# A post-norm RWKV block with a ternary feed-forward on one core: the down projection in three 16-bit products, and a step whose parts stand in another order

## The chip, the core and the metric

The kernel runs on one NeuronCore of a Trainium2 chip. The core has five engines with queues of their own, which meet only through semaphores: TensorE (matmuls; PE in the profile, its weight loads PEld), VectorE (DVE), ScalarE (ACT), GpSimd (POOL) and SyncE (SP), which here only issues transfers. The metric is the device time of one execution in microseconds (us).

## What is computed

The input is x, 8 sequences of 2048 tokens with 256 channels, fp32. Cut to what matters:

```python
# attention part (RWKV)
shifted = x moved by one token
k, v    = (x*mix_k + shifted*(1-mix_k)) @ Wk, (x*mix_v + shifted*(1-mix_v)) @ Wv
r       = sigmoid((x*mix_r + shifted*(1-mix_r)) @ Wr)
rwkv    = wkv(k, v)          # a recurrence over the tokens, with a running maximum
x1      = layernorm(x + (r * rwkv) @ Wo)
# feed-forward part
h   = layer_norm(x1, ln1) @ ternary(w1).T + b1         # 256 -> 1024
h   = layer_norm(gelu(h), ln2) @ ternary(w2).T + b2    # 1024 -> 256
out = layernorm(x1 + h)
```

ternary(w) rounds w / mean(|w|) to -1, 0 or 1 and scales back.

## The kernel before

**Tiles and steps.** The 16384 tokens are 32 blocks of TOK = 512 tokens (4 per sequence); a block's tokens are also seen as Q = 4 groups of 128, its 256 channels as KC = 2 halves, the 1024 hidden channels as FC = 8 chunks. Each engine has a function `step(i, j)` (j = i mod 4), and `steps` calls it for i = 0 to 35: 0 to 4 unrolled, then a loop, then the last ones unrolled. `here(i - 3)` is true while block i - 3 exists. A step works on five blocks at once: the k, v and r projections and the recurrence of block i, the output projection and first norm of block i - 1, the up projection and GELU of block i - 2, the down projection of block i - 3, the last norm and store of block i - 4. Nothing plans the order: each engine's order is the one in which its `step` lists the calls, and an instruction waits by `wait_ge` on the semaphores that other engines count up.

**TensorE's step.** `kvr(i, 0)` (K, V and R of channel half 0; each in a bank of its own of `kvr_ps`: 0, 1, 2), `down(i-3, 0, 2)` (token groups 0 and 1), `square_rows(i-3)` (column sums of GELU squared, into bank 2 of `up_ps`), `kvr(i, 1)`, `sums(i-3)` (these sums turned to one per token), `down(i-3, 2, Q)`, `turn_h(i-2)` (transposes the normed rows), `att(i-1)` (output projection), `up(i-2)` (8 chunks, each of 2 x 2 matmuls: ternary w1 in bf16 times h as a bf16 part and an fp16 rest). Chunk f of `up` writes bank f mod 3 of `up_ps` and waits from f = 3 on for the GELU of chunk f - 3. K of half 1 waits for `dlt_done` of half 0, V for `v_done`, R for `tr_done`. `down` computes `u.T @ w2c` in fp32; u is the GELU's output (128 x 8 x 512), w2c the ternary w2 times ln2's gain, centred, with a column of ones for the row sum. Its groups alternate between the two banks of `row_ps`, so group q waits for `copy_down(q-2)`, and `att` for `copy_down` 2 and 3.

**ScalarE's step.** `squares` (two halves of u), `values(i, 0)` (copy of V, tanh of R), `copy_down` 0, `z_end(i-4)`, `copy_down` 1, `copy_rows`, `values(i, 1)`, a table load, `weights(i)` (two clamps of the whole dlt, L426 and L427, then the exponential, L429), `copy_sums`, `copy_down` 2, `ln_den(i)`, `copy_down` 3, `high_h(i-2)` (h to bf16), a table load, `gates(i)` (L463 to L468: persistence, then gamma), `gelus(i-2)`.

**VectorE's step.** `wkv_a(i, 0)` (scan with running maximum, L561, and dlt, L564), `z_part(i-4)` (L661, with the statistics, L665 and L670), `stream(i-2)` (L651), `wkv_a(i, 1)`, `mix(i+1)` (the three mixed inputs of the next block, L620), `density(i)` (L570, waits for the exponential), `steps_of_v(i)` (L577), `gate_arg(i)` (L582, waits for `ln_den`), `low_h(i-2)` (L626), `residual(i-1)` (L634 to L645), `wkv_c(i)` (L589 to L612, ends in `rwkv_done`).

**GpSimd's step.** `diffs(i+1)` (L776), `rs_ln3(i-4)`, `rs_ln2(i-3)` (waits for `sums_done` and all of `copy_down`), `rs_ln1(i-1)`, `norm_h(i-1)` (L797). In step 2 it also centres w2 (`centre_w2`, L843). SP issues, per step, the loads of channel-major and token-major x and the store of the block that `z_end` finished, in this order and each behind its wait.

## Time and profile before

| | |
|---|---|
| time, median of 3 runs | 1370.65 us (1370.15 to 1370.86) |
| profiled execution: time, span | 1372.81 us, 1371.0 us |
| busy: PE, PEld, DVE, ACT, POOL | 1255.5, 805.5, 952.4, 880.7, 475.6 us |
| mean granted TensorE clock | 0.977 of full |
| moved by DMA | 54.06 MB, 39 GB/s over the span |

The span runs from the first to the last instruction of one profiled execution; the times in the trace count from its start. Busy shares are of that span. The rows further down are from this one execution. A row of a timeline may merge equal instructions that follow each other (x12); its duration then runs from the first start to the last end. The recorded end of a matmul lies behind the start of the next one, since they are pipelined: what one costs is read from start to start.

### The profile page before, as it was taken

To read this page: it belongs to the slowest core of one execution; us is meant where nothing else is said; L and a number is where in the kernel's file an instruction comes from. 1 tells how busy PE (TensorE), PEld (TensorE's weight loads), DVE (VectorE), ACT (ScalarE), POOL (GpSimd) and SP (SyncE) were. 2 spreads that over 40 slices of the span, in tenths; PEclk is the share of its full clock that TensorE was granted. 3 is DMA by queue.
4 is the path that set the end of the run, shared out by engine and by line. 5 is a ranking of instruction groups with operands and counts; after the bars stand their busy time and mean duration, and the time that the engine had idled before them with its cause. 6 is when DMAs were issued, how large, how long until landed. Compare 5 with 4: busy or idle time off the path is not lost.

```text
span 1371.0 us, 17286 instructions
## 1 busy us (share of the span) xinstructions
PE 1255.5 (92%) x5442; PEld 805.5 (59%) x5442; DVE 952.4 (69%) x1627; ACT 880.7 (64%) x1175; POOL 475.6 (35%) x693
## 2 busy tenths in 40 slices
PE   5458999999999999999999999999999999999995
PEld 2234656665565666556566655656665565666653
DVE  6784777767787766778776677877667787765530
ACT  3463776666677666667766666776666677666553
POOL 3034432234443323444322344432234443222431
PEclk9678999999999999999999999999999999999998
DMA  7001011111101111110111111011111100000000
GB/s 249 0 1 62 10 38 48 46 47 47 44 7 42 46 46 46 46 44 3 44 46 46 46 46 41 6 45 46 46 46 46 40 6 30 32 16 16 17 16 31
DMA packets 47025, 54.06 MB, mean 39 GB/s; under 512 B 3601, under 2 KB 38545, under 8 KB 46993
## 3 DMA queue, kind: packets, MB, share of 16 engines
q1 hardware_dynamic: 46992, 53.66, 12.8%
q8 instruction: 17, 0.28, 0.1%
q14 instruction: 16, 0.12, 0.0%
HBM read 36.88 MB, written 16.78 MB: 39 GB/s over the span
## 4 chain that ended last, share of the span: by engine, by line
PE 57%; ACT 25%; issue 9%; DVE 6%; ACTq 0%; POOL 0%; POOLq 0%; DVEq 0%
PE kvr_ps L276 23%; PE row_ps L345 18%; PE up_ps L327 6%; PE up_ps L329 5%; ACT e L429 4%; PE up_ps L305 4%; DVE hist L570 3%; ACT L526 3%; ACT dlt L468 3%; ACT L540 3%; ACT hT_hi L436 2%; ACT e L426 2%; ACT hist L463 2%; ACT e L427 2%; ACT u L459 1%
## 5 line engine op out<-in xcount | busy, mean ns | idle before, releaser
L345 PE MATMUL row_ps<-w2c,u 128*128 128x257 f32 x2048 | 460.3, 382 | 4.6 <-ACT u L459 2.3
L345 PEld LDWEIGHTS row_ps<-w2c,u 128*128 128x128 f32 x2048 | 386.1, 190 | 74.8 <-issue 16.5
L276 PE MATMUL kvr_ps<-mixed,wkvr 128*128 128x512 f32 x768 | 350.8, 607 | 45.7 <-DVE dlt L564 35.9
L276 PEld LDWEIGHTS kvr_ps<-mixed,wkvr 128*128 128x128 f32 x768 | 146.1, 194 | 234.1 <-issue 182.3
L327 PE MATMUL up_ps<-hT_hi,w_tern 128*128 128x512 bf16 x512 | 195.7, 382 | 43.4 <-ACT u L459 42.1
L561 DVE TENSOR_TENSOR_SCAN hist<-td,hist,kvr_ps 128x512 f32<-128x512 f32 x64 | 82.0, 1282 | 214.4 <-PE kvr_ps L276 214.2
L808 POOL TENSOR_SCALAR rs<-proj 128x4 f32<-128x4 f32 x32 | 25.5, 798 | 590.5 <-ACT proj L475 590.5
L329 PE MATMUL up_ps<-hT_lo,w_tern 128*128 128x512 f16 x512 | 195.3, 381 | 0.0
L459 ACT ACTIVATE u<-up_ps,b1f 128x512 f32<-128x512 f32 x256 | 168.3, 682 | 33.9 <-PE up_ps L329 33.7
L570 DVE TENSOR_TENSOR_SCAN hist<-e,hist 128x512 f32<-128x512 f32 x64 | 78.7, 1271 | 107.3 <-ACT e L429 107.3
L620 DVE SCALAR_TENSOR_TENSOR mixed<-diff,tcol,xT 128x512 f32<-128x512 f32 x192 | 129.8, 745 | 0.1
L475 ACT ACTIVATE proj<-row_ps 128x257 f32<-128x257 f32 x128 | 47.9, 374 | 113.8 <-PE row_ps L345 113.6
L482 ACT ACTIVATE usq<-u 128x2048 f32<-128x2048 f32 x64 | 118.8, 1904 | 1.5
L327 PEld LDWEIGHTS up_ps<-hT_hi,w_tern 128*128 128x128 bf16 x512 | 50.3, 98 | 113.0 <-ACT u L459 56.4
L297 PE MATMUL row_ps<-wo,rwkv 128*128 128x256 f32 x512 | 115.8, 379 | 0.0
L418 ACT ACTIVATE vh<-kvr_ps 128x512 f32<-128x512 f32 x64 | 37.6, 587 | 117.9 <-PE kvr_ps L276 117.9
L487 ACT ACTIVATE z_tok<-z_tok,rs 128x256 f32<-128x256 f32 x128 | 66.3, 589 | 58.9 <-POOL rs L833 58.9
L661 DVE SCALAR_TENSOR_TENSOR z_tok<-proj,rs,x1c 128x256 f32<-128x256 f32 x128 | 85.8, 729 | 25.7 <-POOL rs L821 25.7
L297 PEld LDWEIGHTS row_ps<-wo,rwkv 128*128 128x128 f32 x512 | 94.9, 190 | 12.0 <-issue 0.5
L329 PEld LDWEIGHTS up_ps<-hT_lo,w_tern 128*128 128x128 bf16 x512 | 50.4, 98 | 57.4 <-issue 1.4
L440 ACT ACTIVATE hist<-hist 128x1024 f32<-128x1024 f32 x32 | 33.9, 1060 | 76.9 <-DVE hist L570 76.9
L787 POOL TENSOR_TENSOR rs<-rs,nhalf 128x8 f32<-128x8 f32 x32 | 78.7, 2460 | 2.7
(106 smaller groups left out, 1638.7 us busy)
## 6 DMA issues: line engine op xcount, KB each, us to landing
x_tok<-in_hidden SPq DMA_DIRECT2D x32, 512.0 KB, 3.5
out<-z_tok SPq DMA_DIRECT2D x32, 512.0 KB, 3.3
xT<-in_hidden_by_channel SPq DMA_DIRECT2D x48, 256.5 KB, 4.3
xT<-in_hidden_by_channel SPq DMA_DIRECT2D x16, 256.0 KB, 3.8
u<-in_L_ffn_w SPq DMA_DIRECT2D x1, 1024.0 KB, 7.9
usq<-in_L_ffn_w SPq DMA_DIRECT2D x1, 1024.0 KB, 10.4
wkvr<-in_L_attn_Wk SPq DMA_DIRECT2D x1, 256.0 KB, 2.9
wkvr<-in_L_attn_Wv SPq DMA_DIRECT2D x1, 256.0 KB, 3.2
```

Of the source, the lines that this page charges most:

```text
L276: m = pe.matmul(kvr_ps[:, w, :], wkvr[:, w, c, h * P:(h + 1) * P], mixed[:, w, c, :], start=(c == 0), stop=(c == KC - 1))
L297: m = pe.matmul(row_ps[:, g, q * H:(q + 1) * H], rwkv[:, c, t], wo[:, c, :], start=(c == 0), stop=(c == KC - 1))
L327: pe.matmul(up_ps[:, f % UP, :], w1_tern[:, c, f * P:(f + 1) * P], hT_hi[:, c, :], start=(c == 0), stop=False)
L329: m = pe.matmul(up_ps[:, f % UP, :], w1_tern[:, c, f * P:(f + 1) * P], hT_lo[:, c, :], start=False, stop=(c == KC - 1))
L345: m = pe.matmul(row_ps[:, q % 2, 0:H + 1], u[:, f, t], w2c[:, f, :], start=(f == 0), stop=(f == FC - 1))
L459: act.activation(u[:, f, :], up_ps[:, f % UP, :], ACT.Gelu, bias=b1f[:, f:f + 1]).then_inc(u_done, 1)
L482: act.activation(usq[:, f, :], u[:, f, :], ACT.Square).then_inc(usq_done, 1)
L561: v.tensor_tensor_scan(hist[:, h, MX, 1:TOK + 1], td[:, h:h + 1].broadcast_to([P, TOK]), k, hist[:, h, MX, 0:1], ALU.add, ALU.max).then_in ...
L570: v.tensor_tensor_scan(hist[:, h, DEN, 1:TOK + 1], e1[:, h, :], e2[:, h, :], hist[:, h, DEN, 0:1], ALU.mult, ALU.add).then_inc(den_done, 1)
L620: v.scalar_tensor_tensor(out=mixed[:, w, c, :], in0=diff[:, c, :], scalar=tcol[:, 2 + w, c:c + 1], in1=xT[:, j, c, 0:TOK], op0=ALU.mult, o ...
L661: v.scalar_tensor_tensor(out=z_tok[:, q, :], in0=proj[:, q, 0:H], scalar=rs2[:, 6, q:q + 1], in1=x1c[:, j, q, :], op0=ALU.mult, op1=ALU.ad ...
L787: g.tensor_tensor(rs1[:, 2:4, :], rs1[:, 0:2, :], nhalf[:], ALU.pow).then_inc(rs1_done, 1)
```

## The change

**Arithmetic.** u is split into `u_hi` (bf16, by ScalarE: `high_u`, two halves) and `u_lo = u - u_hi` (fp16, by VectorE: `low_u`, two halves). w2 is split once into `w2_hi` (fp16) and `w2_lo` (fp16 rest). `down` adds three products, u_hi w2_hi, u_hi w2_lo and u_lo w2_hi, in place of one fp32 matmul. Group 0 waits for `low_u`'s first half at chunk 0 and its second at chunk 4.

**Banks.** The column sums of the squares go to bank 1 of `kvr_ps` (V's), the row sums to bank 0 (K's), no longer to `up_ps`. So `square_rows` waits for `v_done`, `sums` for `dlt_done`, and the next block's K for `sums_done`, its V for `sq_copied`.

**Order.** TensorE: both halves of `kvr` first, then down 0 and 1, `turn_h`, down 2 and 3, `att`, then `up` in three pieces with `square_rows` and `sums` between them. ScalarE: the clamps go half by half behind `values`; the squares, `z_end`, `copy_rows` and `copy_sums` move behind the exponential; `gates` is cut into `persists` and `gammas`. VectorE: `low_u` of block i - 3 (second half) between the two scans, `z_part` and `stream` behind the second, the mix of the next block's K ahead of `gate_arg` and of its V and R behind `low_h` (for the first three blocks all of `mix` stays behind the second scan), `wkv_c` ahead of `residual`, `low_u` of block i - 2 (first half) last. In the first steps the casts of w2 are added.

The diff, cut to its core (what only threads semaphores or renames is left out):

```diff
-SQ_BANK = 2
+SUM_BANK, SQ_BANK = 0, 1
...
-        w2c = sb("w2c", [P, FC, H + 1])
+        w2_hi = sb("w2_hi", [P, FC, H + 1], F16)
+        w2_lo = sb("w2_lo", [P, FC, H], F16)
...
+        u_hi = sb("u_hi", [P, FC, TOK], BF16)
+        u_lo = sb("u_lo", [P, FC, TOK], F16)
...
         @block.tensor
             def kvr(i, h):
...
+                    if h == 0 and w == SUM_BANK and here(i - 4):
+                        pe.wait_ge(sums_done, i - 3)
+                    if h == 0 and w == SQ_BANK and here(i - 4):
+                        pe.wait_ge(sq_copied, i - 3)
...
             def square_rows(i):
                 pe.wait_ge(usq_done, 2 * (i + 1))
+                if here(i + 3):
+                    pe.wait_ge(v_done, KC * (i + 4))
...
             def sums(i):
                 pe.wait_ge(sq_copied, i + 1)
+                if here(i + 3):
+                    pe.wait_ge(dlt_done, KC * (i + 4))
...
             def down(i, q0, q1):
...
                     for f in range(FC):
-                        m = pe.matmul(row_ps[:, q % 2, 0:H + 1], u[:, f, t], w2c[:, f, :],
-                                      start=(f == 0), stop=(f == FC - 1))
+                        if q == 0 and f % (FC // 2) == 0:
+                            pe.wait_ge(lo_done, 2 * i + f // (FC // 2) + 1)
+                        pe.matmul(row_ps[:, q % 2, 0:H + 1], u_hi[:, f, t], w2_hi[:, f, :],
+                                  start=(f == 0), stop=False)
+                        pe.matmul(row_ps[:, q % 2, 0:H], u_hi[:, f, t], w2_lo[:, f, :],
+                                  start=False, stop=False)
+                        m = pe.matmul(row_ps[:, q % 2, 0:H + 1], u_lo[:, f, t], w2_hi[:, f, :],
+                                      start=False, stop=(f == FC - 1))
...
             def step(i, j):
                 if here(i):
                     kvr(i, 0)
-                if here(i - 3):
...
-                    down(i - 3, 0, 2)
-                    square_rows(i - 3)
-                if here(i):
                     kvr(i, 1)
...
                 if here(i - 3):
-                    sums(i - 3)
-                    down(i - 3, 2, Q)
...
+                    down(i - 3, 0, 2)
                 if here(i - 2):
...
                     turn_h(i - 2)
+                if here(i - 3):
+                    down(i - 3, 2, Q)
                 if here(i - 1):
...
                     att(i - 1)
...
                 if here(i - 2):
-                    up(i - 2)
+                    up(i - 2, 0, 3)
+                if here(i - 3):
+                    square_rows(i - 3)
+                if here(i - 2):
+                    up(i - 2, 3, 6)
+                if here(i - 3):
+                    sums(i - 3)
+                if here(i - 2):
+                    up(i - 2, 6, FC)
...
         @block.scalar
+            def clamps(i, h):
+                n = KC * i + h
+                act.wait_ge(dlt_done, n + 1)
+                if later(i):
+                    act.wait_ge(rwkv_done, i)
+                act.activation(e1[:, h, :], dlt[:, h, :], ACT.Relu).then_inc(relu_done, 1)
+                act.activation(e2[:, h, :], dlt[:, h, :], ACT.Relu, scale=-1.0).then_inc(relu_done, 1)
...
+            def high_u(i, part):
+                f = slice(part * FC // 2, (part + 1) * FC // 2)
+                if later(i):
+                    act.wait_ge(down_ready, Q * i)
+                act.wait_ge(u_done, FC * i + FC // 2 * (part + 1))
+                act.activation(u_hi[:, f, :], u[:, f, :], ACT.Copy).then_inc(hi_done, 1)
...
             def step(i, j):
-                if here(i - 3):
-                    squares(i - 3, 0)
-                    squares(i - 3, 1)
                 if here(i):
                     values(i, j, 0)
...
                 if here(i):
+                    clamps(i, 0)
                     values(i, j, 1)
+                    clamps(i, 1)
                     act.preload_act_table_set("natural_log_exp_and_others")
                     weights(i)
                 if here(i - 3):
-                    copy_sums(i - 3)
-                    copy_down(i - 3, 2)
+                    copy_down(i - 3, 0)
...
+                    squares(i - 3, 0)
+                    copy_down(i - 3, 1)
                 if here(i):
                     ln_den(i)
...
+                    act.preload_act_table_set("gelu_and_others")
                 if here(i - 2):
...
                     high_h(i - 2)
-                if here(i):
-                    act.preload_act_table_set("gelu_and_others")
-                    gates(i)
+                if here(i - 3):
+                    copy_down(i - 3, 2)
+                if here(i):
+                    persists(i)
+                if here(i - 3):
+                    copy_down(i - 3, 3)
+                if here(i):
+                    gammas(i)
+                if here(i - 3):
+                    squares(i - 3, 1)
+                if here(i - 4):
+                    z_end(i - 4)
...
-                    gelus(i - 2)
+                    gelus(i - 2, 0, 3)
+                if here(i - 3):
+                    copy_rows(i - 3)
+                if here(i - 2):
+                    gelus(i - 2, 3, 5)
+                    high_u(i - 2, 0)
+                    gelus(i - 2, 5, 6)
+                if here(i - 3):
+                    copy_sums(i - 3)
+                if here(i - 2):
+                    gelus(i - 2, 6, FC)
+                    high_u(i - 2, 1)
+                if at(i, 2):
+                    act.wait_ge(w2_centred, 1)
+                    act.activation(w2_hi[:, :, 0:H], w2_full, ACT.Copy).then_inc(w2_hi_done, 1)
...
         @block.vector
+            def low_u(i, part):
+                f = slice(part * FC // 2, (part + 1) * FC // 2)
+                v.wait_ge(hi_done, 2 * i + part + 1)
+                v.tensor_tensor(u_lo[:, f, :], u[:, f, :], u_hi[:, f, :], ALU.subtract).then_inc(lo_done, 1)
...
             def step(i, j):
+                early = isinstance(i, int) and i < 3
                 if here(i):
                     wkv_a(i, 0)
...
+                if at(i, 3):
+                    v.wait_ge(w2_hi_done, 1)
+                    v.tensor_tensor(w2_lo[:], w2_full, w2_hi[:, :, 0:H], ALU.subtract).then_inc(w2_done, 1)
+                if here(i - 3):
+                    low_u(i - 3, 1)
+                if here(i):
+                    wkv_a(i, 1)
+                if early:
+                    mix(i + 1, (j + 1) % JT, 0, 3)
...
                 if here(i - 4):
                     z_part(i - 4, j)
                 if here(i - 2) and not at(i, 2):
                     stream(i - 2, (j - 2) % JT)
-                if here(i):
-                    wkv_a(i, 1)
-                if here(i + 1):
-                    mix(i + 1, (j + 1) % JT)
+                if here(i - 4):
+                    z_stats(i - 4)
                 if here(i):
                     density(i)
                     steps_of_v(i, j)
+                if here(i + 1) and not early:
+                    mix(i + 1, (j + 1) % JT, 0, 1)
+                if here(i):
                     gate_arg(i)
                 if here(i - 2):
                     low_h(i - 2)
+                if here(i + 1) and not early:
+                    mix(i + 1, (j + 1) % JT, 1, 3)
+                if here(i):
+                    wkv_c(i, j)
                 if here(i - 1):
                     residual(i - 1, (j - 1) % JT)
...
-                if here(i):
-                    wkv_c(i, j)
+                if here(i - 2):
+                    low_u(i - 2, 0)
```

## Rows read from the trace of the kernel before

**Rows 1.** Busy time by stretch: us, busy (count) per engine, granted clock, DMA.

```profile
158.84:1239.30 1080.46, 1041.23 (x4538) 670.04 (x4537) 793.29 (x1358) 731.69 (x973) 393.04 (x568) 1.00 0.13 38
...
679.07:719.09 40.02, 38.57 (x170) 24.83 (x169) 29.26 (x51) 27.11 (x37) 14.47 (x21) 1.00 0.14 39
...
104.75:109.83 5.08, 5.08 (x43) 2.32 (x43) 4.05 (x7) 1.30 (x2) 2.01 (x2) 0.50 0.18 54
```

**Rows 2.** TensorE's own waits, 158.84 to 1239.30: total us, times, longest.

```profile
PE up_ps L327 <- ACT u L459: 39.2, 27, 1.5
```

**Rows 3.** Timeline of TensorE in one step: start, us, what.

```profile
679.07 5.31 PE L276 MATMUL kvr_ps<-mixed,wkvr 128*128 128x512 f32 x12
...
684.22 7.12 PE L345 MATMUL row_ps<-w2c,u 128*128 128x257 f32 x32
...
691.27 1.92 PE L305 MATMUL up_ps<-usq,ones 128*32 128x512 f32 x16
...
698.38 0.95 PE L312 MATMUL up_ps<-ones,sqrow 128*128 128x1 f32 x8
...
707.10 3.62 PE L297 MATMUL row_ps<-wo,rwkv 128*128 128x256 f32 x16
```

**Rows 4.** Timeline of TensorE, 16-bit matmuls in the head and in the step.

```profile
104.75 0.16 PE L373 MATMUL up_ps<-b_hi,w_tern 128*128 128x1 bf16 x1 [4.85 <-DVE const_row L700]
...
105.58 0.17 PE L374 MATMUL up_ps<-b_lo,w_tern 128*128 128x1 f16 x1
...
710.55 0.38 PE L327 MATMUL up_ps<-hT_hi,w_tern 128*128 128x512 bf16 x1
...
712.93 0.38 PE L329 MATMUL up_ps<-hT_lo,w_tern 128*128 128x512 f16 x1
```

**Rows 5.** Timeline of ScalarE, in the step and at the end.

```profile
679.99 3.71 ACT L482 ACTIVATE usq<-u 128x2048 f32<-128x2048 f32 x2
...
714.03 2.49 ACT L459 ACTIVATE u<-up_ps,b1f 128x512 f32<-128x512 f32 x4
...
1356.24 0.39 ACT L475 ACTIVATE proj<-row_ps 128x257 f32<-128x257 f32 x1 [3.09 <-PE row_ps L345]
```

**Rows 6.** ScalarE by line in that step: count, busy us, mean ns, idle before.

```profile
L487 ACT ACTIVATE z_tok<-z_tok,rs 128x256 f32<-128x256 f32 x4 | 2.1, 589 | 1.7 <-POOL rs L833 1.7
...
L429 ACT ACTIVATE e<-e 128x2048 f32<-128x2048 f32 x1 | 1.9, 1911 | 0.0
...
L475 ACT ACTIVATE proj<-row_ps 128x257 f32<-128x257 f32 x4 | 1.5, 373 | 2.9 <-PE row_ps L345 2.9
...
L526 ACT ACT_TABLE_LOAD x1 | 1.3, 1283 | 0.0
...
L465 ACT ACTIVATE hist<-hist 128x1024 f32<-128x1024 f32 x1 | 1.1, 1063 | 0.0
```

**Rows 7.** Timeline of VectorE, head, step and step 31.

```profile
80.38 2.36 DVE L695 TENSOR_TENSOR w_tern<-u 128x2048 bf16<-128x2048 f32 x1
...
681.07 1.28 DVE L561 TENSOR_TENSOR_SCAN hist<-td,hist,kvr_ps 128x512 f32<-128x512 f32 x1 [0.95 <-PE kvr_ps L276]
...
683.06 2.78 DVE L661 SCALAR_TENSOR_TENSOR z_tok<-proj,rs,x1c 128x256 f32<-128x256 f32 x4
...
687.60 1.64 DVE L651 SCALAR_TENSOR_TENSOR x1c<-x_tok,rs,const_row 128x256 f32<-128x256 f32 x4
...
704.47 2.46 DVE L570 TENSOR_TENSOR_SCAN hist<-e,hist 128x512 f32<-128x512 f32 x2 [3.28 <-ACT e L429]
...
1243.20 1.67 DVE L661 SCALAR_TENSOR_TENSOR z_tok<-proj,rs,x1c 128x256 f32<-128x256 f32 x4
```

**Rows 8.** Timeline of GpSimd, step 2 and the step.

```profile
116.23 5.88 POOL L843 TENSOR_TENSOR w2c<-w2c,z_tok 128x256 f32<-128x256 f32 x8
...
682.48 1.90 POOL L776 TENSOR_TENSOR diff<-xT 128x1024 f32<-128x1024 f32 x1
```

**Rows 9.** The page, costliest groups: a 16-bit weight load.

```profile
L327 PEld LDWEIGHTS up_ps<-hT_hi,w_tern 128*128 128x128 bf16 x512 | 50.3, 98 | 113.0 <-ACT u L459 56.4
```

More of the change, by code:

```diff
@@ L310, in sums, with up @@
                 pe.wait_ge(sq_copied, i + 1)
+                if here(i + 3):
+                    pe.wait_ge(dlt_done, KC * (i + 4))
                 for q in range(Q):
-                    m = pe.matmul(up_ps[:, SQ_BANK, q:q + 1], sqrow[:, q * P:(q + 1) * P], ones[:, 0:1],
+                    m = pe.matmul(kvr_ps[:, SUM_BANK, q:q + 1], sqrow[:, q * P:(q + 1) * P], ones[:, 0:1],
                                   start=True, stop=True)
                 m.then_inc(sums_ready, 1)
-            def up(i):
-                for f in range(FC):
+            def up(i, f0, f1):
+                for f in range(f0, f1):
                     if f >= UP:
                         pe.wait_ge(u_done, FC * i + f - UP + 1)
-                    if f == SQ_BANK and at(i, 0):
+                    if f == 2 and at(i, 0):
                         pe.wait_ge(b1_done, 1)
-                    if f == SQ_BANK and here(i - 1):
-                        pe.wait_ge(sums_done, i)
                     for c in range(KC):
@@ L445, in copy_rows @@
                     act.wait_ge(sums_ready, i)
[L446 removed]
+                act.activation(sqrow[:], kvr_ps[:, SQ_BANK, :], ACT.Copy).then_inc(sq_copied, 1)
             def copy_sums(i):
@@ L451, in copy_sums, with gelus, persists @@
                     act.wait_ge(rs2_done, i)
-                act.activation(sq_tok[:], up_ps[:, SQ_BANK, 0:Q], ACT.Copy, scale=1.0 / 32).then_inc(sums_done, 1)
-            def gelus(i):
+                act.activation(sq_tok[:], kvr_ps[:, SUM_BANK, 0:Q], ACT.Copy, scale=1.0 / 32).then_inc(sums_done, 1)
+            def gelus(i, f0, f1):
                 if later(i):
-                    act.wait_ge(down_ready, Q * i)
-                for f in range(FC):
+                    act.wait_ge(lo_done, 2 * i)
+                for f in range(f0, f1):
                     act.wait_ge(up_ready, FC * i + f + 1)
                     act.activation(u[:, f, :], up_ps[:, f % UP, :], ACT.Gelu, bias=b1f[:, f:f + 1]).then_inc(u_done, 1)
-            def gates(i):
+            def persists(i):
                 act.wait_ge(garg_done, i + 1)
@@ L466, in gates, with gammas @@
                                bias=0.5, scale=0.5).then_inc(persist_done, 1)
+            def gammas(i):
+                act.wait_ge(garg_done, i + 1)
                 for h in range(KC):
@@ L515, in step @@
                     weight_abs()
-                if here(i - 3):
-                    copy_down(i - 3, 0)
-                if here(i - 4):
-                    z_end(i - 4)
-                if here(i - 3):
-                    copy_down(i - 3, 1)
-                    copy_rows(i - 3)
                 if here(i):
+                    clamps(i, 0)
                     values(i, j, 1)
-                if here(i):
+                    clamps(i, 1)
                     act.preload_act_table_set("natural_log_exp_and_others")
@@ L612, in wkv_c, with mix @@
                     v.tensor_copy(hist[:, :, :, 0], hist[:, :, :, TOK]).then_inc(carried, 1)
-            def mix(i, j):
+            def mix(i, j, w0, w1):
                 v.wait_ge(diff_done, i + 1)
-                for w in range(3):
+                for w in range(w0, w1):
                     if later(i):
@@ L753, in _ @@
             v.wait_ge(carried, 1)
-            mix(0, 0)
+            mix(0, 0, 0, 3)
             steps(step, v)
```

38 lines of the change are left out of this document (17 added, 21 removed).

## The prediction

> **What bounds the kernel now.** Read first the busy time by stretch, then TensorE's own waits, then one step on each engine. 27 of the 32 steps are alike and take 1080.46 us, 40.02 each; 158.84 us lie before them and 131.70 behind [rows 1]. In one of them TensorE is busy 38.57 of 40.02 us at full granted clock, VectorE 29.26, ScalarE 27.11, GpSimd 14.47. TensorE's only wait there is one for a GELU, 39.2 us over the 27 steps, 1.45 each [rows 2]. So TensorE bounds the step, and what it sheds comes back, until another engine or a round trip between engines is as long.
>
> **Down projection on TensorE.** Every fp32 matmul is two records. 32 of them (two token blocks) start at 684.22 and the next work at 691.27: 7.05 us, 0.220 per record, 14.1 per step for both calls [rows 3]. The new form has 4 x 8 x 3 = 96 matmuls of 256 or 257 columns in 16 bits. No row of before has that size. The nearest are the up projection's of 512 columns in 16 bits, 12 of them from 710.55 to 712.93, 0.216 apart, of which half is 0.108; and the bias columns, 32 pairs of a 128x128 load and a matmul of one column between 104.75 and 105.58, 0.027 apart [rows 4]. So a 16-bit load is no limit beside 257 columns. I take 0.110: 96 x 0.110 = 10.5, **3.6 us less per step**, and TensorE is busy 35.0. Below it 0.107 bounds (257 columns at 2.4 GHz), above it 0.220, a record of the old form.
>
> **What the other engines get.** ScalarE: two casts of u, 128x2048 each, which nothing of before does; two squares of that size, one right behind the other, take 3.71 from start to end [rows 5], and the next instruction starts a little before that end: 1.8 each, +3.6. Two clamps of 1024 become four of 512 (a row of 1024-wide passes has 1.06 [rows 6], four GELUs of 512 take 2.49 [rows 5]): +0.2. About 31 in all. VectorE: two subtractions of 128x2048 with two SBUF inputs and a 16-bit result. The one at 80.38 (fp32 inputs, bf16 result) took 2.36 [rows 7]: +4.7, 34 in all. Below it bounds half of that, if the 16-bit input helped; above it 2.36 and a wait for one whole GpSimd instruction of 1.90 [rows 8]. GpSimd gets nothing new, but its rs_ln2 waits for the row sums, which move to the step's end. On SP's queue the store of an output block is ahead of the next column load; z_end moves to 27 us into the step, and that load has two steps more before it is asked for. The moved waits of kvr on `sums_done` and `sq_copied` are costed below. The three compute engines now lie within 4 us of each other, so busy sums no longer decide, and the step has to be laid out.
>
> **The step laid out.** t = 0 where kvr(i, 0) starts; durations from [rows 3 to 7].
> kvr takes 5.15 per half, both now at the head: to 10.3. K of half 0 is scanned from 2.0 (679.07 to 681.07), its dlt ends at 4.0, low_u's second half at 6.4. K of half 1 arrives at 7.15, its dlt ends at 9.15. z_part (1.7 alone, 2.8 with GpSimd beside it), stream 1.6 and the statistics 1.8 end between 14.3 and 15.4.
> ScalarE: V and R of half 0, their copies and two clamps end before 8. R of half 1 at 10.5, Tanh 0.6, two clamps 1.1, table 1.3, Exp 1.9: 15.4. VectorE's density 2.5: 17.9. Meanwhile ScalarE does copy_down 0, a square and copy_down 1 (2.4, hidden under density). Ln 1.1, table 1.3, high_h 1.2, copy_down 2 (0.4): 21.9.
> TensorE: down 0 and 1 to 15.6, turn_h 0.9, down 2 and 3 to 21.7; copy_down 0 (15.7) and 1 (17.8) are there before they are asked for. att's first half waits for copy_down 2, its second for copy_down 3, which is queued behind `persists`, which waits for gate_arg (VectorE: steps_of_v 19.1, the mix of K, new at this place, 20.5, gate_arg 21.6). Two passes of 1.0 from 21.8, then the copy: 24.3. att stalls some 0.8 and ends at 26.0.
> ScalarE goes on with no gap: gammas 1.2 (25.4), square 1.8, z_end 2.0 (29.2), three GELUs 1.9, copy_rows 0.6, two GELUs 1.3, high_u 1.8, GELU 0.6, copy_sums 0.1: **35.7**. The next K, which goes to the bank of the sums, waits for that last copy.
> TensorE from 26.0: up 0 to 2 (2.6), square_rows 1.85, up 3 to 5 (2.6), sums 0.8, up 6 and 7 (1.7): **35.6**. Up 3 at 30.5 finds the first GELU done (29.9): the present 1.45 goes.
> VectorE: low_h 23.1, mix of V and R 25.7, wkv_c (two scans, three passes of 1024) 32.1, residual 3.1, low_u's first half 2.4 (high_u ended at 34.9): **37.6**, against the next scan at 35.7 + 2.0.
> GpSimd: rs_ln2, rs_ln1 and norm_h end near 13 of the next step; turn_h asks at 15.6.
> Three loops close within 0.2 of each other at 35.7. I take **36.0**, with 0.3 for hand-overs that add up: 4.0 less than now. Below it 34.7 bounds, TensorE's work with no wait; above it 38, each of four joins half a microsecond worse.
>
> **The port of VectorE and GpSimd.** z_part's four instructions take 2.78 where GpSimd's diff of 1.90 starts just ahead of them, and 1.67 where it doesn't [rows 7, 8]. low_u also has two SBUF inputs. Its halves run at -0.8 to 1.7 and 4.0 to 6.4, on top of rs_ln2 and rs_ln1, and so push norm_h and diff onto z_part, stream and the statistics behind 9.15. Laid out with one such hit they end at 15.4, just as Exp does; a second hit is rival A.
> The Trainium skill, "SBUF — State Buffer", section "Who interferes with whom", states that a VectorE instruction with two SBUF inputs contends with a GpSimd instruction that reads SBUF, and that the later one is blocked for the whole of the earlier. By that rule the 1.1 us is a wait and low_u brings two more holds per step; the trace's two rows agree with it, and none shows low_u itself.
>
> **Head.** Two moves count. The clamps of half 0 leave the path ahead of Exp (some 1 less in steps 1 and 2). `residual` (3.1) stands behind wkv_c (6.4): in step 1 that delays the next scan, net 0.2 of both, and in step 2 the row constants come after wkv_c and residual, so bias_cols and up(0) go from 104.75 to about 113.5. GpSimd's centring of w2 (5.88 from 116.23 [rows 8]) slides with them, longer by low_u's hold, to about 129. ScalarE's cast of w2 (1.8) has values(3, 0) queued behind it; VectorE subtracts (2.4), then low_u, then scans half 1 at about 136. Exp ends near 142, as in a step that began at 126.7; step 4 starts at 162.7, against 158.84: **+4**. Bounds: 0, and +9 if TensorE, idle longer, runs these steps at its lower clock, as at 104.75 after 4.85 us without work (granted 0.50, 1.2 GHz [rows 1]).
>
> **Tail.** Step 31: 36.0. Step 32 has no kvr: down waits for low_u until 5.6, end 28.7. Step 33 has no att: 25.4. Step 34: down ends at 14.9, but the second square is queued behind copy_down 3, and square_rows, copy, sums and copy follow in series, to 21.5; before, they ran under down. Then the closing stretch, 14.4 from the end of the last copy_down (1356.24 + 0.39) to the span's end [rows 5]: 35.9. Together 126.0 against 131.7: **-5.7**.
>
> **Sum**, on the profiled execution: span 1371.0 - 27 x 4.0 + 4 - 5.7 = 1261.3, and 1263.1 with the 1.8 around the span. That execution took 1372.81, 2.16 above the median of the three runs; so the median comes to **1261**.
>
> **Rivals.**
> A. The port, at z_part and stream: density starts 0.9 behind Exp, and as ScalarE has no gap from Ln on, all of the step is late. 1261 + 27 x 0.9 = 1285. For it: the margin is nil. Against it: with no hit 1 us is spare. 0.20.
> B. The joins: copy_down 3 behind `persists` behind gate_arg, or copy_sums behind high_u, with a partner later than laid out. 37.6 to 39.8 per step, 1304 to 1364, say 1325. 0.11.
> C. ScalarE's and VectorE's chains are shorter than laid out and TensorE's work alone bounds: 34.9, so 1231. Against it: ScalarE's chain has no gap to give. 0.08.
> D. Slower: 257 columns do not cover a load. A matmul would then take the 0.110 and a load's recorded 0.098 [rows 9], 20 us per step, TensorE 44.5 busy and 45 with its stalls: 1370 + 27 x 5 = 1505. It decides from (40.0 - 24.5) / 96 = 0.16 per matmul on. Against it: pairs 0.027 apart [rows 4]. 0.04.
> E. No change: the chains fill all that TensorE gives up, 40.0 again. 0.02.
>
> **How the numbers follow.** The forecast has 0.55; its own range is 1245 to 1277 (35.5 to 36.5 per step, head and tail by 2). The range holds A, the upper third of C and all of the forecast, which with a little of B makes 8 in 10: 1240 to 1300. About 0.2% is what a measurement of this kernel tells from no change. Faster 0.94, same 0.02, slower 0.04.
>
> **What would show it.** Right: steps 36.0 apart; 0.110 between down's matmuls; TensorE busy 35 per step, no wait for a GELU, short ones for copy_down ahead of att and for copy_sums ahead of K; ScalarE with no idle time from Ln to copy_sums; low_u 2.4; up(0) after 113. Wrong: matmuls over 0.12 apart; density released by VectorE's own work, not by Exp (A); K or att waiting over 1 us (B).

## The result

The changed kernel takes **1263.96 us** (median of four runs, 1262.99 to 1268.84) against 1370.4 (1368.77 to 1370.86) for the kernel before, measured beside it: a ratio of 0.923, with an interval of 0.921 to 0.926. Faster, by 7.7%; forecast were 1261 and a range of 1240 to 1300. The profiled execution has a span of 1261.2 us, where the working came to 1261.3. That the two agree to a tenth is partly luck: of the three stretches in the table below, two came out shorter than forecast and the third longer by as much.

The page of the changed kernel, busy time of the engines, the chain that ended last (the work followed back from the last instruction, at each step to what released it) by engine, and the group of a weight load of `down`:

```profile
PE 1155.0 (92%) x6466; PEld 713.0 (57%) x6466; DVE 1076.2 (85%) x1692; ACT 983.4 (78%) x1304; POOL 522.9 (41%) x693
...
PE 53%; ACT 19%; issue 13%; DVE 6%; POOL 3%; ACTq 0%; DVEq 0%; POOLq 0%
...
L355 PEld LDWEIGHTS row_ps<-w_hi,u_hi 128*128 128x128 bf16 x1024 | 99.5, 97 | 33.9 <-issue 13.2
```

TensorE is busy 1155 us in place of 1255.5, but VectorE has risen by 124, ScalarE by 103 and GpSimd by 47; of the chain 53% is TensorE's and 19% ScalarE's. The recorded weight load of 97 ns is as long as in [rows 9] and hidden behind 257 columns.

The changed kernel, busy time by stretch (us, then busy time and count of PE, PEld, DVE, ACT and POOL, granted clock, DMA share, GB/s). In order: head, the 27 like steps, one of them, the tail, and two pieces of the tail:

```profile
0.00:160.43 160.43, 97.29 (x410) 55.09 (x411) 118.53 (x160) 88.56 (x118) 32.93 (x44) 0.84 0.21 67
160.43:1126.56 966.13, 957.79 (x5401) 592.00 (x5401) 891.96 (x1411) 816.51 (x1081) 442.17 (x567) 1.00 0.14 42
625.65:661.45 35.80, 35.48 (x202) 21.96 (x201) 32.87 (x53) 30.22 (x41) 17.53 (x21) 1.00 0.15 44
1126.56:1261.20 134.64, 99.93 (x657) 65.93 (x656) 65.73 (x123) 78.30 (x107) 47.77 (x82) 0.91 0.06 20
1226.00:1230.00 4.00, 2.63 (x15) 1.99 (x16) 3.73 (x8) 0.28 (x1) 1.40 (x1) 0.74 0.00 0
1241.00:1247.00 6.00, 4.59 (x24) 2.13 (x16) 0.00 (x0) 2.49 (x6) 0.32 (x2) 0.55 0.25 87
```

| | before | forecast | after |
|---|---|---|---|
| head, to the start of step 4 | 158.84 | 162.7 | 160.43 |
| each of 27 steps | 40.02 | 36.0 (laid out: 35.7) | 35.78 |
| tail, from step 31 on | 131.70 | 126.0 | 134.64 |

966.13 / 27 = 35.78, against 40.02 in [rows 1]. The steps gave 6.5 more than forecast (27 x 0.24, since 4.0 was taken off 40.02) and the head cost 2.3 less; the tail cost 8.6 more: it did not gain 5.7, it lost 2.9.

TensorE's own waits in the 27 steps, where [rows 2] had a wait for a GELU (total us, times, longest):

```profile
PE row_ps L305 <- ACT proj L500: 8.3, 27, 0.3
```

The wait for a GELU is gone, and this is the stall laid out ahead of `att`'s second half. One step on TensorE (start, us, what; t = 0 is 625.65):

```profile
625.65 10.56 PE L284 MATMUL kvr_ps<-mixed,wkvr 128*128 128x512 f32 x24
636.05 0.27 PE L355 MATMUL row_ps<-w_hi,u_hi 128*128 128x257 f16 x1
...
641.35 1.04 PE L294 MATMUL up_ps<-ident,hn 128*128 128x128 f32 x8
...
647.60 1.99 PE L305 MATMUL row_ps<-wo,rwkv 128*128 128x256 f32 x8
649.91 1.99 PE L305 MATMUL row_ps<-wo,rwkv 128*128 128x256 f32 x8 [0.32 <-ACT proj L500]
651.74 0.38 PE L337 MATMUL up_ps<-hT_hi,w_tern 128*128 128x512 bf16 x1
...
661.45 0.67 PE L284 MATMUL kvr_ps<-mixed,wkvr 128*128 128x512 f32 x1
```

48 matmuls of `down` from 636.05 to 641.35 are 0.1104 each; the other 48, from 642.23 to 647.60, take 5.37 with what follows them, so that the four groups cost 10.7 per step, against 14.1 in the form of [rows 3]. The two halves of `att` start 2.31 apart; where neither waits they take 3.46 to 3.56 together (3.46 in the kernel before, 3.56 in the run with the copy between, below), 1.73 to 1.78 each, so the stall is 0.5 to 0.6, of which the row shows 0.32 as idle (the recorded end of a matmul lies behind the start of what may follow).

The same step on ScalarE, the instructions ahead of that copy and the last copy of the step (some left out between):

```profile
639.20 1.91 ACT L451 ACTIVATE e<-e 128x2048 f32<-128x2048 f32 x1
...
643.63 1.06 ACT L462 ACTIVATE hist<-hist 128x1024 f32<-128x1024 f32 x1 [0.18 <-DVE hist L618]
...
647.43 1.07 ACT L485 ACTIVATE hist<-dlt 128x1024 f32<-128x1024 f32 x1
648.52 1.06 ACT L487 ACTIVATE hist<-hist 128x1024 f32<-128x1024 f32 x1
649.49 0.37 ACT L500 ACTIVATE proj<-row_ps 128x257 f32<-128x257 f32 x1
...
661.17 0.17 ACT L474 ACTIVATE sq_tok<-kvr_ps 128x4 f32<-128x4 f32 x1
```

From Ln at 643.63 there is next to no idle time up to the copy of the fourth group, L500 at 649.49, which is queued behind both passes of `persists` (L485, L487). `att`'s second half starts 0.42 after the start of that copy. The layout against this step: Exp starts at 13.6 (laid out 13.5), VectorE's density at 15.5 (15.4), the last copy of `down` starts at 23.8 and is done at 24.2 (24.3), `att` ends at 26.1 (26.0), `copy_sums` is done at 35.7 (35.7), `low_u`'s first half at 37.4 (37.6).

The instructions of that step that meet at the port, on VectorE's timeline:

```profile
629.74 2.28 DVE L680 TENSOR_TENSOR u_lo<-u,u_hi 128x2048 f16<-128x2048 f32 x1
...
634.81 1.67 DVE L714 SCALAR_TENSOR_TENSOR z_tok<-proj,rs,x1c 128x256 f32<-128x256 f32 x4
636.39 1.97 DVE L704 SCALAR_TENSOR_TENSOR x1c<-x_tok,rs,const_row 128x256 f32<-128x256 f32 x4
...
641.14 2.46 DVE L618 TENSOR_TENSOR_SCAN hist<-e,hist 128x512 f32<-128x512 f32 x2 [0.94 <-ACT e L451]
```

And on GpSimd's, with the last occurrence of the same operation at the end of the kernel:

```profile
629.75 2.41 POOL L891 TENSOR_SCALAR rs<-rs,wmean 128x4 f32<-128x4 f32 x1 [0.22 <-POOL rs L888]
...
635.27 3.89 POOL L867 TENSOR_SCALAR hn<-x_tok,rs 128x256 f32<-128x256 f32 x4 [0.29 <-POOL rs L859]
...
1249.36 0.26 POOL L891 TENSOR_SCALAR rs<-rs,wmean 128x4 f32<-128x4 f32 x1 [0.22 <-POOL rs L888]
```

`low_u` takes 2.28 (2.36 was taken), and `z_part` (L714) takes 1.67, as without GpSimd in [rows 7], although `norm_h` (L867) runs beside it. This time GpSimd pays: its operation of four elements at L891 takes 2.41 while `low_u`'s second half runs, and 0.26 undisturbed at 1249.36; L878, of four elements too, takes 1.56 beside the first half and 0.20 at 1246.68; `norm_h` takes 3.89, and 2.19 at 117.50 in the head. Density is released by Exp, not by VectorE's own work.

### The profile page after: what moved, and what is told of

Its sections match the earlier page's. It is cut to its first block, busy times and chain, and to the rows that moved or that the text cites. A ratio compares the mean times of both kernels' runs of the same rounds, so it can differ in the third digit from the quotient of the medians.

```text
span 1261.2 us, 19765 instructions
## 1 busy us (share of the span) xinstructions
PE 1155.0 (92%) x6466; PEld 713.0 (57%) x6466; DVE 1076.2 (85%) x1692; ACT 983.4 (78%) x1304; POOL 522.9 (41%) x693
## 3 DMA queue, kind: packets, MB, share of 16 engines
q1 hardware_dynamic: 46992, 53.66, 13.6%
## 4 chain that ended last, share of the span: by engine, by line
PE 53%; ACT 19%; issue 13%; DVE 6%; POOL 3%; ACTq 0%; DVEq 0%; POOLq 0%
PE kvr_ps L284 24%; PE up_ps L337 8%; PE up_ps L339 8%; PE row_ps L305 5%; PE kvr_ps L315 5%; ACT e L451 5%; DVE hist L618 3%; ACT hT_hi L458 3%; ACT L559 3%; ACT hist L485 2%; PE kvr_ps L324 2%; ACT proj L500 1%; ACT e L446 1%; ACT e L447 1%; POOL hn L867 1%
## 5 line engine op out<-in xcount | busy, mean ns | idle before, releaser
L355 PE MATMUL row_ps<-w_hi,u_hi 128*128 128x257 f16 x1024 | 282.5, 276 | 12.4 <-DVE u_lo L680 11.6
L878 POOL TENSOR_SCALAR rs<-proj 128x4 f32<-128x4 f32 x32 | 47.7, 1492 | 573.7 <-ACT sq_tok L474 573.7
L359 PE MATMUL row_ps<-w_hi,u_lo 128*128 128x257 f16 x1024 | 280.1, 274 | 0.0
L357 PE MATMUL row_ps<-w_lo,u_hi 128*128 128x256 f16 x1024 | 278.2, 272 | 0.0
L481 ACT ACTIVATE u<-up_ps,b1f 128x512 f32<-128x512 f32 x256 | 163.5, 686 | 28.7 <-PE up_ps L339 27.7
L680 DVE TENSOR_TENSOR u_lo<-u,u_hi 128x2048 f16<-128x2048 f32 x64 | 146.3, 2286 | 31.5 <-ACT u_hi L507 31.5
L507 ACT ACTIVATE u_hi<-u 128x2048 bf16<-128x2048 f32 x64 | 122.0, 1906 | 2.9
L867 POOL TENSOR_SCALAR hn<-x_tok,rs 128x256 f32<-128x256 f32 x128 | 115.3, 912 | 9.0 <-POOL rs L859 9.0
L355 PEld LDWEIGHTS row_ps<-w_hi,u_hi 128*128 128x128 bf16 x1024 | 99.5, 97 | 33.9 <-issue 13.2
L357 PEld LDWEIGHTS row_ps<-w_lo,u_hi 128*128 128x128 bf16 x1024 | 101.4, 99 | 22.2 <-issue 9.6
L359 PEld LDWEIGHTS row_ps<-w_hi,u_lo 128*128 128x128 f16 x1024 | 98.7, 96 | 15.3
L618 DVE TENSOR_TENSOR_SCAN hist<-e,hist 128x512 f32<-128x512 f32 x64 | 78.7, 1270 | 30.2 <-ACT e L451 30.2
```

The source lines that it names most:

```text
L355: pe.matmul(row_ps[:, q % 2, 0:H + 1], u_hi[:, f, t], w2_hi[:, f, :], start=(f == 0), stop=False)
L357: pe.matmul(row_ps[:, q % 2, 0:H], u_hi[:, f, t], w2_lo[:, f, :], start=False, stop=False)
L359: m = pe.matmul(row_ps[:, q % 2, 0:H + 1], u_lo[:, f, t], w2_hi[:, f, :], start=False, stop=(f == FC - 1))
L481: act.activation(u[:, f, :], up_ps[:, f % UP, :], ACT.Gelu, bias=b1f[:, f:f + 1]).then_inc(u_done, 1)
L507: act.activation(u_hi[:, f, :], u[:, f, :], ACT.Copy).then_inc(hi_done, 1)
L680: v.tensor_tensor(u_lo[:, f, :], u[:, f, :], u_hi[:, f, :], ALU.subtract).then_inc(lo_done, 1)
```

## The experiments

All are ratios to the kernel before, run beside it. The changed kernel's 0.923 (0.921 to 0.926) is what to hold them against.

| | median us | ratio (interval) | step 4 starts | each step | tail |
|---|---|---|---|---|---|
| changed kernel | 1263.96 | 0.923 (0.921 to 0.926) | 160.4 | 35.78 | 134.6 |
| two products | 1280.4 | 0.937 (0.933 to 0.940) | 160.8 | 36.52, mean | 129.1 |
| order alone | 1323.9 | 0.966 (0.964 to 0.968) | 160.4 | 38.21 | 130.5 |
| arithmetic alone | 1441.0 | 1.051 (1.050 to 1.053) | 166.3 | 41.6 to 42.8 | |
| no low part | 1251.3 | 0.913 (0.912 to 0.915) | 158.0 | 35.78 | 125.2 |
| copy between | 1248.4 | 0.912 (0.910 to 0.913) | 161.4 | 35.20 | 133.5 |
| head | 1257.2 | 0.918 (0.916 to 0.919) | 157.1 | 35.78 | 132.9 |
| tail | 1260.0 | 0.921 (0.919 to 0.923) | 160.8 | 35.78 | 129.3 |
| all three | 1235.7 | 0.901 (0.900 to 0.902) | 154.7 | 35.21 | 128.8 |
| two products, copy between | 1278.6 | 0.932 (0.929 to 0.935) | 165.7 | 36.27, mean | 131.6 |

### Is it the order or the arithmetic?

**Order alone:** the new banks and orders, with `down` in fp32 as before; no `high_u`, no `low_u`, and the waits on them replaced by waits for the GELU and for `down`.

```diff
-                        pe.matmul(row_ps[:, q % 2, 0:H + 1], u_hi[:, f, t], w2_hi[:, f, :],
-                                  start=(f == 0), stop=False)
...
+                        m = pe.matmul(row_ps[:, q % 2, 0:H + 1], u[:, f, t], w2c[:, f, :],
+                                      start=(f == 0), stop=(f == FC - 1))
```

> The new order and banks with the old fp32 down projection, no casts and no subtraction of u. Theory 1 (TensorE's work, 35.15 - 10.6 + 14.1 = 38.65 us, is then longer than the loop over copy_down 3, and the 1.45 us GELU wait is gone through the order): 38.7 us per step, about 1337 us. Theory 2 (the order only makes room for the casts and gains nothing alone): 40.0 us per step, about 1370 us.

**Arithmetic alone:** the kernel before with the three products; `high_u` (both halves) behind the last GELU, `low_u` (both) behind the first scan of the next step.

```diff
                     gelus(i - 2)
+                    high_u(i - 2, 0)
+                    high_u(i - 2, 1)
...
+                if here(i - 3):
+                    low_u(i - 3, 0)
+                    low_u(i - 3, 1)
```

> The three 16-bit products in the old order and the old bank; both casts of u behind the last GELU, both subtractions behind the first scan and dlt of the next step. Theory 1 (down then waits some 2.4 us for the low part, the squares and all of ScalarE behind them are 3.6 us later, and the 1.45 us GELU wait stays or grows): 39.2 us per step, about 1350 us. Theory 2 (the 16-bit products give their 3.5 us in any order): 36.5 us per step, about 1275 us.

The order alone gives 1.81 per step (38.21, expected 38.7), and TensorE has no wait left in its 27 steps (busy 1031.76 of 1031.76):

```profile
160.41:1192.17 1031.76, 1031.76 (x4538) 672.28 (x4537) 761.46 (x1356) 739.71 (x1027) 291.73 (x568) 1.00 0.13 40
```

The arithmetic alone makes the kernel 5.1% slower. TensorE's own waits in its steps 5 to 29 (207 to 1250, 25 steps):

```profile
PE row_ps L349 <- DVE u_lo L654: 70.4, 49, 2.3
PE up_ps L331 <- ACT u L467: 41.5, 24, 1.7
PE row_ps L301 <- ACT proj L483: 27.4, 25, 1.1
```

Two waits per step for `low_u`, 2.8 together; the wait for a GELU is still there, 1.7; and a new one of 1.1 for a copy ahead of `att`. About one step in four takes 42.5 to 42.8 in place of 41.6: in them the granted clock also falls behind the wait for `low_u` (0.90 over the 16.85 us from 290.95, which take 15.6 in the others). With the squares and the copies queued behind them, two casts in a row put back all of ScalarE's step, whose copy of V comes at 257.34:

```profile
250.14 3.70 ACT L490 ACTIVATE u_hi<-u 128x2048 bf16<-128x2048 f32 x2
253.74 3.70 ACT L497 ACTIVATE usq<-u 128x2048 f32<-128x2048 f32 x2
```

The direction was expected, the size was not: 41.6 and more against 39.2. Only the wait for the low part had been priced, not what else is queued behind the casts. So neither part is worth its forecast without the other: one frees 3 us of TensorE that the old order can't use, and the other makes room for it.

### Which loop sets the step?

Three loops were laid out at 35.6 to 35.7, and a run that shortens one leaves the others.

**Two products:** the product with `w2_lo` is left out (so w2's fp16 rest doesn't count). TensorE has 32 matmuls less per step.

```diff
-                        pe.matmul(row_ps[:, q % 2, 0:H], u_hi[:, f, t], w2_lo[:, f, :],
-                                  start=False, stop=False)
```

> The changed kernel with the product u_hi x w2_lo left out, so the low part of w2 is missing from the output; TensorE has 3.5 us less work per step, all else is as in the changed kernel. Theory 1 (the step closes over a loop that holds no down matmul: kvr 10.4 us, then ScalarE and VectorE up to copy_down 3 at 24.2 us, then the second half of att, up, square_rows and sums, 11.5 us): no change against the changed kernel, 35.7 to 35.8 us per step, about 1264 us, with TensorE's wait for copy_down 3 longer or ahead of both halves of att. Theory 2 (TensorE's work alone bounds): 32.3 us per step, about 1170 us.

**No low part:** `low_u` is left out, and the third product reads `u_hi` in place of `u_lo` (so u's rest is lost). TensorE has as much to do and waits for `high_u` where it waited for `low_u`; VectorE has 4.6 us less.

```diff
-                        m = pe.matmul(row_ps[:, q % 2, 0:H + 1], u_lo[:, f, t], w2_hi[:, f, :],
+                        m = pe.matmul(row_ps[:, q % 2, 0:H + 1], u_hi[:, f, t], w2_hi[:, f, :],
...
-                    low_u(i - 3, 1)
...
-                    low_u(i - 2, 0)
```

> The changed kernel without VectorE's subtractions of u: the third product reads u_hi in place of u_lo, so the output counts the high part twice and lacks the low one. VectorE has 4.6 us less per step and the port it shares with GpSimd is held twice less. Theory 1 (loop over copy_down 3, in which VectorE has only density, steps_of_v, one mix and gate_arg): 35.6 to 35.8 us per step, about 1262 us. Theory 2 (VectorE, busy 32.9 of 35.8 us, or its port bounds the step): 1 to 3 us less per step, 1180 to 1237 us.

**Copy between:** the fourth copy of `down` moves ahead of the second pass of `persists`; where there is no block to gate, it stays in its place.

```diff
                 act.activation(hist[:, :, PERSIST, 1:TOK + 1], dlt[:], ACT.Tanh, scale=-0.5).then_inc(per_done, 1)
+                if here(i - 3):
+                    copy_down(i - 3, 3)
...
-                if here(i - 3):
+                elif here(i - 3):
                     copy_down(i - 3, 3)
```

> The changed kernel with copy_down 3 put between the two passes of persists. Theory 1 (the loop over copy_down 3 sets the step; the copy is then done about 0.9 us earlier and the second half of att no longer waits; next is ScalarE's own chain, which has some 0.5 us idle per step between Ln and copy_sums): 35.3 us per step, about 1252 us. Theory 2 (another loop, through VectorE or ScalarE, is just as long): 35.8, about 1264 us.

Without `low_u` the steps stay at 35.78 to the hundredth: VectorE's load and the port set nothing there. The 11.9 us of its shorter span come from the ends, 2.4 from the head and 9.4 from the tail. With a third of `down` gone, the steps that run at the full granted clock still take 35.80, so TensorE's work sets nothing either. In total this kernel is 16 us slower than the changed one, which neither theory had; the last section shows why. With the copy moved by one pass the step is 0.58 shorter and TensorE never waits:

```profile
161.40:1111.91 950.51, 950.50 (x5401) 594.33 (x5401) 888.54 (x1411) 810.42 (x1081) 450.12 (x567) 1.00 0.14 43
```

So the changed kernel's step is the round trip over that copy: `kvr`, Exp, density, Ln, gate_arg, `persists` and the copy to 24.26, where `att`'s second half starts, then 11.54 of TensorE's work to the next K. And right below it, 0.58 away, lies TensorE's own work, 35.20.

**Two products and copy between**, the two edits above together, to see whether a third loop follows:

> Two products (u_hi x w2_lo left out of the output) and copy_down 3 between the passes of persists: TensorE has 3.5 us less work per step and the loop over copy_down 3 is about 0.9 us shorter. Theory 1 (the next loop is ScalarE's own chain, from the Tanh of R to copy_sums, which in the changed kernel has 0.48 us idle in 35.8): 35.2 to 35.4 us in a step at full clock, and, as in the kernel with two products alone, about 1.1 more in steps in which TensorE's clock falls while it waits. Theory 2 (with TensorE and the loop over copy_down 3 out of the way no loop is near): below 34 us per step.

At the full clock its steps take 35.18 to 35.28, though TensorE has 3.5 us less to do. In place of the fourth copy the third is waited for (TensorE's own waits, 200 to 1100):

```profile
PE row_ps L305 <- ACT proj L500: 53.6, 25, 2.2
PE row_ps L355 <- ACT proj L500: 19.8, 25, 0.8
```

The third copy ends at 21.9 in the layout, `att`'s first half starts at 21.9 in this trace too, and 13.3 us of TensorE's work follow: 35.2, the same as TensorE's whole work in copy between. The time was expected, but for ScalarE's chain up to `copy_sums`, and not for this copy. Taking more from TensorE gives nothing at this order. In total this kernel is 30 us slower than copy between: its 27 steps are 28.8 longer, by the steps at the lower clock, and its head 4.3.

### The head and the tail

**Head:** `residual` and the constants go ahead of `wkv_c` in the first three steps.

```diff
-                if here(i):
+                if here(i) and not early:
                     wkv_c(i, j)
                 if here(i - 1):
                     residual(i - 1, (j - 1) % JT)
...
+                if here(i) and early:
+                    wkv_c(i, j)
```

> The changed kernel with residual ahead of wkv_c in the first three steps, as before the change. Theory 1 (in step 2 the row constants stand behind wkv_c, so bias_cols and up(0) come 6.8 us late, and all behind them): bias columns at about 104.5 in place of 111.5, step 4 starts at about 155 in place of 160.4, about 1258 us. Theory 2 (GpSimd's centring of w2, slowed at the port, sets step 3 whatever stands ahead): step 4 at 159 to 160, about 1263 us.

**Tail:** in steps 32 to 34 ScalarE does both squares first and `copy_rows` and `copy_sums` behind the second copy of `down`, and TensorE does `square_rows` and `sums` ahead of `turn_h`.

```diff
+                last = isinstance(i, int) and i >= NT
+                if last and here(i - 3):
+                    square_rows(i - 3)
+                    sums(i - 3)
                 if here(i - 2):
...
                     turn_h(i - 2)
...
+                if here(i - 3) and last:
+                    squares(i - 3, 0)
+                    squares(i - 3, 1)
```

> The changed kernel with both squares first, and square_rows and sums behind down 0 and 1, in steps 32 to 34, where no block is left to project. Theory 1 (the late sums make norm_h late, so turn_h waits 2.25 us in steps 32 and 33, and in step 34 squares, sums and copies stand in series behind down): 1.4 us less in each of steps 32 and 33 and 4.4 less in step 34, about 1257 us. Theory 2 (the tail is long because down waits for low_u, 5.4 us in each of these steps): less than 2 us gained.

**All three:** copy between, head and tail together.

> The three edits together: copy_down 3 between the passes of persists, the old order of residual and wkv_c in the first three steps, the early sums in the last ones. Theory 1: the gains add up, 12 + 6 + 7, about 1239 us. Theory 2 (no gain in the steady steps): about 1251 us.

Head: the bias columns start at 104.38 instead of 111.51, 7.1 earlier, but step 4 starts only 3.3 earlier, at 157.10, between the two expectations. GpSimd's chain from rs_ln1 to the end of w2's centring now starts beside `wkv_c`, most of whose instructions have two SBUF inputs, and its `norm_h` meets `low_u`'s first half. It takes 107.36 to 123.37, 16.0 us, against 12.7 in the changed kernel (114.50 to 127.23). In the changed kernel:

```profile
114.50 0.19 POOL L853 TENSOR_SCALAR rs<-mv 128x4 f32<-128x4 f32 x1 [27.51 <-DVE x1c L704]
...
117.50 2.19 POOL L867 TENSOR_SCALAR hn<-x_tok,rs 128x256 f32<-128x256 f32 x4 [0.24 <-POOL rs L859]
119.65 7.58 POOL L913 TENSOR_TENSOR usq<-usq,z_tok 128x256 f32<-128x256 f32 x8
```

With `residual` first:

```profile
107.36 0.99 POOL L855 TENSOR_SCALAR rs<-mv 128x4 f32<-128x4 f32 x1 [23.40 <-DVE x1c L704]
...
113.69 4.21 POOL L869 TENSOR_SCALAR hn<-x_tok,rs 128x256 f32<-128x256 f32 x4 [0.24 <-POOL rs L861]
117.87 5.50 POOL L915 TENSOR_TENSOR usq<-usq,z_tok 128x256 f32<-128x256 f32 x8
```

And `low_u` on VectorE in that run:

```profile
114.64 2.29 DVE L680 TENSOR_TENSOR u_lo<-u,u_hi 128x2048 f16<-128x2048 f32 x1 [1.09 <-ACT u_hi L507]
```

An operation on four elements grows from 0.19 to 0.99 and `norm_h` from 2.19 to 4.21, while the centring, which in the changed kernel had `low_u` beside it, shrinks from 7.58 to 5.50. So the centring ends 3.9 earlier, of which step 4 keeps 3.3: half 1 of `kvr` in step 3 waits in both kernels for a copy of V behind the cast of w2, but here it runs at a lower clock (granted 0.77 from 120 to 135, against 1.00 in step 3 of the changed kernel), and Exp starts 3.3 earlier.

Tail: 134.6 becomes 129.3, so 5.3 of the 7.2 expected. By total times this run is not told apart from the changed kernel (the intervals overlap); the stretch in the trace is the evidence, and a microsecond or two of it could be the spread of the tail from run to run (below). Both profiled executions are the fastest of their kernels. All three together are the fastest version, 1235.7 us, 28 us below the changed kernel; the sum of the three gains, 15.6 + 6.8 + 4.0 = 26.4, shows that they add (expected 1239).

## Why the prediction was right, and where it was not

**Down projection on TensorE: right.** 0.1104 against 0.110 per matmul, and 3.4 less per step (14.09 to 10.67, start to start) against 3.6. The bracket from halved 512-column matmuls and the pairs of one column was narrow because it came from both sides; rival D is out.

**The step laid out: right, and for the reason given.** 35.78 against 35.7 laid out; the 0.3 "for hand-overs that add up" was not needed. Of three loops within 0.2, the runs say which one counts: `copy_down` 3 behind `persists`, with a stall of 0.58 that was priced at 0.8. Added up in this order, the gain of 4.24 per step splits so, each from a run: 40.02 to 38.21 by the order (the GELU's 1.45 and 0.36 more), 38.21 to 35.20 by the arithmetic (TensorE's work without a wait, from copy between), and 0.58 back for the copy. TensorE's work without a wait is 35.2, not the 34.7 named as the bound below: `down` takes 10.7 from start to start (10.5 laid out), `kvr` 10.4 (10.3), `att` 3.56 (about 3.45), `up` 7.04 (6.9). ScalarE's terms as they stand add up to 35.5, not 35.7; it was laid out with no gap and has 0.48 idle among its GELUs (waits of 0.31 and 0.17), so that it ends at 35.7 all the same. So of the rivals B and E are out, and C was nearer than it looked: its 34.9 would have been 35.2, one pass of `persists` away.

**The port: wrong victim.** One hold was put on `z_part` (2.8) and none on `stream` (1.6). Measured, `z_part` has none (1.67), `stream` 1.97, and VectorE is done with the statistics at 14.6, not at 15.4. The holds are on GpSimd: 1.4 at L878, 2.2 at L891 and 1.7 at `norm_h`; the first two are `low_u`'s, two per step as the prediction took from the rule. In these rows the one that starts first loses nothing: `low_u` starts 0.8 ahead of L878 and 0.01 ahead of L891, and `z_part` 0.46 ahead of `norm_h`. The Trainium skill, "SBUF — State Buffer", section "Who interferes with whom", says that issue order decides who is blocked; these rows agree. Rival A needed a second hold on VectorE. In the 27 steps VectorE's scan at L618 waits for Exp every time, so A is out.

**Head: mechanism right, size off by 2.3.** Two terms were off: the bias columns start at 111.5, not 113.5, and the centring of w2 ends at 127.2, not 129; step 4 follows at 160.4, not 162.7. `residual` behind `wkv_c` is the cause, as laid out: with it first, step 4 starts at 157.1.

**Tail: the mis-sized term, 8.6 us.** The step of the prediction that failed is "Step 32 ... 28.7. Step 33 ... 25.4. Step 34 ... 35.9". From one copy of the sums to the next (1162.2, 1193.5, 1221.8) and then to the end they take 31.2, 28.4 and 39.4. TensorE in step 32, step 33 the same:

```profile
1174.17 1.09 PE L294 MATMUL up_ps<-ident,hn 128*128 128x128 f32 x8 [2.25 <-POOL hn L867]
```

`down`'s wait for `low_u` is as laid out: its second half is there 5.5 into the step (5.6). But `turn_h` then waits 2.25 for `norm_h`. The layout had rs_ln2, rs_ln1 and `norm_h` near 13 of the step, with `turn_h` asking at 15.6 behind 10.3 us of `kvr`. Without `kvr` it asks 9.7 us into the step, and `norm_h` ends at 11.9, held at the port on the way (L891 takes 1.39, `norm_h` 2.82). The layout of the tail checked `down` against `low_u` and forgot the other engine that starts at the late sums. In step 33 `square_rows` and the wait behind it take 0.5 more than in a like step (2.35 for 1.86): without `att`, `up` comes to its fourth chunk before the first GELU, which stands behind `z_end`, is done at 1216.6. In step 34 it is the clock, and then the chain of the sums:

```profile
1238.85 1.90 ACT L514 ACTIVATE usq<-u 128x2048 f32<-128x2048 f32 x1
...
1243.77 0.60 ACT L468 ACTIVATE sqrow<-kvr_ps 128x512 f32<-128x512 f32 x1 [1.06 <-PE kvr_ps L315]
1246.33 0.17 ACT L474 ACTIVATE sq_tok<-kvr_ps 128x4 f32<-128x4 f32 x1 [1.96 <-PE kvr_ps L324]
```

`down` ends 16.7 into the step (forecast 14.9); the granted clock is 0.74 from 1226 to 1230 and 0.72 from 1226 to 1232, which is worth about 1.7 of the 1.8 (an estimate: 0.28 of 6 us, TensorE being busy in most of it). The chain square, row sums, copy, sums, copy then takes from 1238.85 to 1246.50, at a clock of 0.55 from 1241 to 1247, and ends 24.7 into it (21.5): TensorE has waited before `square_rows`, and most of its matmuls there run at 1.2 GHz. The chain takes 7.7 where 6.6 was laid out. The closing stretch takes 14.7 (14.4). The run that tests this is the one with the sums early: the tail is 129.3, and the wait of `turn_h` is gone. Without `low_u` the tail is 125.2, since `down` starts earlier (its waits for `low_u` were 1.60 and 2.23), but the wait of `turn_h` stays, though GpSimd is no longer held by `low_u`:

```profile
1169.27 1.09 PE L294 MATMUL up_ps<-ident,hn 128*128 128x128 f32 x8 [2.10 <-POOL hn L863]
```

So it is the late sums that make `norm_h` late, and the port adds to it. With the fp32 `down`, which is longer and waits for no `low_u`, the new order has no such wait, and a tail of 130.5.

**What stays open.** With the sums early, step 34 keeps a granted clock of 1.00 throughout `down`, so the order and the clock changed together there; no run separates how much of the tail's loss is the clock alone. The same tail code took 134.6, 133.5 and 132.9 in three kernels, so a microsecond or two of it is the run's. The order alone gives 0.36 more per step than the wait that it removes; no run says why.

## What to carry to other kernels

When the busy sums of engines come within a tenth of each other, lay one step out instruction by instruction, and then lay out the first and the last steps too: a chain that ends at 13 of 36 us has no slack in a step that has lost ten of its first microseconds. A change of arithmetic and a change of order can be worth their price only together: test each alone before you credit either. And look for a small instruction queued behind a long one that another engine waits for: moving one copy by one pass of 1.06 us was worth 0.58 in each of 27 steps.
